# Zeroed matmuls as filler on TensorE in the loading phase, the first front and two attention steps of a fused audio tower

### What is the reference?

```python
h = tok(x, W, b)                       # einsum('bpf,df->bpd', patches, W) + b
h = h + attn(layernorm(h))             # 8 heads of 16: softmax(q k^T / 4) v, then Wo, bo
h = h + peer_ffn(layernorm(h))

def peer_ffn(x):                       # product keys
    q = (x @ W_q).reshape(b, n, 2, HEADS, DIM_KEY).transpose(2, 0, 1, 3, 4)
    sim = jnp.einsum('pbnhd,hkpd->pbnhk', q, keys)          # 2 x 8 heads x 64 keys
    sx, ix = jax.lax.top_k(sim[0], 16)
    sy, iy = jax.lax.top_k(sim[1], 16)
    all_scores = (sx[..., :, None] + sy[..., None, :]).reshape(b, n, HEADS, 256)
    scores, pk_idx = jax.lax.top_k(all_scores, 16)
    h = jnp.einsum('bnd,bnhkd->bnhk', x, down_embed[pk_idx])
    h = jax.nn.softmax(scores, axis=-1) * jax.nn.gelu(h, approximate=False)
    return jnp.einsum('bnhk,bnhkd->bnd', h, up_embed[pk_idx])
```

### What does the change do?

A tile `warm` of 128 x 512 is zeroed by VectorE as its first work. `keep_warm(n)` issues n float32 matmuls of 128 x 128 by 512 columns on it into the bank F1; nobody reads the results. Eight are issued before TensorE waits for the first loads. In step -1 two more follow each part of slots 0 and 1 (`front_tok`, `front_center`), and one follows each of slots 4 to 7, behind a wait for the copies of `w_sim`. In step 0 one is put into each of the 8 slots, and in step 1 into each of the slots 0 to 5, between the attention work and the other parts of the slot.

```diff
--- before.py
+++ after.py
@@ -94,6 +94,7 @@
         bq_odd = sb("bq_odd", [128, 1])
         bo_all = sb("bo_all", [128, 1])
 
+        warm = sb("warm", [128, 512])
         xT = sb("xT", [128, GB, 2, NSEG])
         hT = [sb(f"hT{i}", [128, COLS]) for i in range(2)]
         hR = sb("hR", [128, COLS])
@@ -159,6 +160,7 @@
         first_loaded = sem("first_loaded")
         ffn_loaded = sem("ffn_loaded")
         filled = sem("filled")
+        warm_filled = sem("warm_filled")
         wsim_ps = sem("wsim_ps")
         wsim_ready = sem("wsim_ready")
         bo_ps = sem("bo_ps")
@@ -428,6 +430,13 @@
                     if i % HEADS == HEADS - 1:
                         last.then_inc(wsim_ps, 1)
 
+            def keep_warm(n):
+
+                for _ in range(n):
+                    mm(F1[:], warm[:, 0:128], warm[:], start=True, stop=True)
+
+            pe.wait_ge(warm_filled, 1)
+            keep_warm(8)
             pe.wait_ge(first_loaded, N_FIRST)
 
             mm(CT[:, 0:1], w_att[:, 3, :], cols[:, COL_BV:COL_BV + 1], start=True, stop=True).then_inc(bo_ps, 1)
@@ -482,10 +491,17 @@
                         values(g, G, n - 1)
                     if n == 0 and has(G - 1):
                         values(g - 1, G - 1, 7)
+                    if G == 0 or G == 1 and n < 6:
+                        keep_warm(1)
                     for part in slot[n]:
                         part()
+                        if G == -1 and n < 2:
+                            keep_warm(2)
                     if n == 2 and G == -1:
                         fold_keys()
+                    if G == -1 and n > 3:
+                        pe.wait_ge(wsim_ready, 3)
+                        keep_warm(1)
 
             step.engine = pe
             steps(step)
@@ -823,6 +839,7 @@
                 at = slice(tiles[0], tiles[-1] + 1)
                 dve.reciprocal(rden[:, at, :], den[:, at, :]).then_inc(rden_ready, 1)
 
+            dve.memset(warm[:], 0.0).then_inc(warm_filled, 1)
             dve.memset(w_up[:], 0.0).then_inc(filled, 1)
             for v in vx:
                 last = dve.memset(v[:], 0.0)
```

### Where does the old version spend its time?

The page is one execution under the profiler, slowest core; times in us unless marked ns, Lnnn a source line. Parts: engine busy times, 40 slices in busy tenths (PEclk is TensorE's granted clock), DMA queues, the critical chain, the costliest instruction groups (busy, mean ns, idle before and its releaser), DMA issues.

```text
span 746.4 us, 18966 instructions
## 1 busy us (share of the span) xinstructions
PE 608.2 (81%) x4034; PEld 425.5 (57%) x4034; DVE 626.4 (84%) x5572; ACT 492.0 (66%) x1464; POOL 434.5 (58%) x972
## 2 busy tenths in 40 slices
PE   5999898888888888888898888888888889854322
PEld 4666666566666566666666656655666666533111
DVE  1111149999999999889989999989999998999995
ACT  2454757779787786867777778787587775662322
POOL 1010214485868677584857485857658483759484
PEclk9656979799999998989989899997799995785655
DMA  4000000001010100000010101010000000000000
GB/s 121 21 1 21 1 22 1 23 1 33 1 33 1 32 2 12 22 6 28 0 31 1 32 1 31 0 32 0 4 27 1 12 1 12 2 11 1 11 0 21
DMA packets 10059, 11.55 MB, mean 15 GB/s; under 512 B 1402, under 2 KB 7596, under 8 KB 9900
## 3 DMA queue, kind: packets, MB, share of 16 engines
q1 hardware_dynamic: 9964, 10.61, 4.9%
HBM read 7.59 MB, written 3.01 MB: 14 GB/s over the span
## 4 chain that ended last, share of the span: by engine, by line
PE 61%; ACT 14%; DVE 14%; issue 5%; POOL 4%; DMA 0%; ACTq 0%; SPq 0%; POOLq 0%; DVEq 0%
PE ps L327 13%; PE ps L396 9%; PE ps L285 8%; PE ps L335 7%; PE ps L348 7%; ACT probs L546 4%; DVE sims L744 4%; PE ps L359 3%; DVE best L742 3%; DVE best L747 2%; PE ps L313 2%; PE ps L304 2%; ACT L546 2%; ACT L598 2%; PE ps L292 2%
## 5 line engine op out<-in xcount | busy, mean ns | idle before, releaser
L744 DVE MATCH_REPLACE8 sims<-best,sims 128x64 f32<-128x64 f32 x768 | 152.3, 273 | 0.0
L327 PE MATMUL ps<-kT,q_even 32*92 32x92 f32 x512 | 98.8, 276 | 60.2 <-ACT probs L546 60.2
L776 DVE TENSOR_REDUCE negm<-ps 92x4 f32<-92x368 f32 x128 | 73.4, 578 | 87.3 <-PE ps L327 87.1
L914 POOL TENSOR_TENSOR cand<-best 128x32 f32<-128x32 f32 (+5 forms) x528 | 129.0, 281 | 28.4 <-DVE best L747 28.2
L396 PE MATMUL ps<-w_sim,xn2T 128*128 128x358 f32 x288 | 124.5, 547 | 7.2 <-ACT sims L593 6.6
L546 ACT ACTIVATE probs<-ps,negm 92x92 f32<-92x92 f32 x512 | 128.3, 336 | 2.6 <-DVE negm L776 2.4
L327 PEld LDWEIGHTS ps<-kT,q_even 32*92 32x92 f32 x512 | 66.4, 170 | 108.0 <-ACT probs L546 82.1
L747 DVE MAX8 best<-sims 128x8 f32<-128x64 f32 x768 | 105.2, 292 | 0.0
L593 ACT ACTIVATE sims<-ps 128x358 f32<-128x358 f32 x144 | 68.3, 477 | 54.8 <-PE ps L396 54.0
L742 DVE MAX8 best<-sims 128x8 f32<-128x64 f32 x768 | 103.8, 265 | 0.0
L744 DVE MATCH_VALUE_LOAD sims<-best,sims 128x8 f32 x768 | 103.5, 144 | 0.0
(11 more groups left out here) (107 smaller groups left out, 1337.5 us busy)
## 6 DMA issues: line engine op xcount, KB each, us to landing
xT<-x_dram SPq DMA_DIRECT2D x16, 372.0 KB, 3.0
out_dram<-out_sb SPq DMA_DIRECT2D x32, 64.0 KB, 1.5
out_dram<-out_sb SPq DMA_DIRECT2D x16, 56.0 KB, 1.7
qk<-qkpack_dram SPq DMA_DIRECT2D x1, 768.0 KB
w_tok<-wpack_dram SPq DMA_DIRECT2D x1, 256.0 KB, 2.7
w_att<-wpack_dram SPq DMA_DIRECT2D x1, 256.0 KB, 3.0
center<-wpack_dram SPq DMA_DIRECT2D x1, 64.0 KB, 2.6
ident<-wpack_dram SPq DMA_DIRECT2D x1, 64.0 KB, 2.7
```

Of the source, the lines that this page charges most:

```text
L327: last = mm(S[n % 2][0:NP, j * NP:(j + 1) * NP], q[r:r + 32, b * NP:(b + 1) * NP], kT[G % 2][r:r + 32, b * NP:(b + 1) * NP], start=True, s ...
L744: last = dve.match_replace(out=src, in_to_replace=best[:, t, p, h, 0:8], in_values=src, imm_value=TAKEN)
L776: dve.tensor_reduce(negm[:, n, :], S[n % 2][0:NP, 0:COLS].rearrange("p (j k) -> p j k", j=4), AX_X, ALU.max, negate=True).then_inc(max_rea ...
L914: last = tt(dst, sx, sy, ALU.add)
```

### How long did it take before?

| what | value |
|---|---|
| median of 3 runs | 750.15 us (743.17, 750.15, 757.1) |
| span of the profiled execution | 746.4 us |
| the profiled execution's own time | not listed apart from its span |
| mean granted TensorE clock | 0.830 |
| TensorE busy (matmul) | 608.2 us, 81% |
| VectorE busy | 626.4 us, 84% |
| ScalarE busy | 492.0 us, 66% |
| GpSimd busy | 434.5 us, 58% |

### What was expected?

It took a TensorE-ScalarE chain to bound the kernel until about 110 us, then VectorE to near the end. Late start +5, first step -8, next step -1, next front_tok -1 made -5: 745 us, 8 in 10 between 733 and 757.

### Faster or slower?

The kernel now needs 1.8% more time.

| | before | changed |
|---|---|---|
| median of 20 runs each | 750.14 us (736.63 to 757.94) | 758.88 us (750.68 to 764.64) |
| span of the profiled execution | 746.4 us | 757.5 us |
| mean granted TensorE clock | 0.830 | 0.844 |
| TensorE busy (matmul) | 608.2 us | 626.5 us |
| VectorE busy | 626.4 us | 627.5 us |

The changed kernel is slower: 8.7 us by the medians, a ratio of 1.018 (95% interval 1.0138 to 1.0223), which is 10 to 17 us; whether it is more than 2% stays open. Runs more than 1.5% above the fastest one of the same kernel are left out of the ratio, and both kernels spread by 2 to 3%, so ratio and medians can differ by some us. The mean clock rose and the time rose with it.

What follows compares the result with a forecast made beforehand.

Steps and rivals of the forecast that it cites:

- the fillers hold the clock in steps 0 and 1: First two attention steps: the step of 37.5 us was to run at full clock, where TensorE had been at 1.2 GHz.
- The strongest way to a loss that the prediction named: Fillers don't hold the clock; the 14 in two steps cost 1.7 us each without return: about 770 us; slower overall 0.05.
- a loading-phase filler costs little: Loading phase: eight fillers, 1.7 us each or 0.85 at full clock, end near 10 us; front_tok starts 4 to 5 late.
- the first attention step begins about 5 us late: Loading step: the w_sim wait and fillers between the first scores delay the first attention step to 32 us, +5 us.
- step 0 gives 8 us back: First attention step: at full clock, with fillers of 0.85 us per slot, it takes 29.3 us instead of 37.5, -8 us.
- step 1 gives 1 back: Second attention step: gains 2.4 us on front_tok and 2 at its end, pays about 3.5 for six fillers, -1 us.
- The 2 us forecast for the end of the step: End of the second attention step, where the clock had fallen before: a gain of 2 us.
- only the advance of VectorE's first top-k work counts: VectorE sets the pace from about 110 us; changes ahead gain only the advance of when it has its top-k work.
- The sum: Whole kernel: +5 -8 -1 -1 = -5 us, giving 745 us.
- The 1 us forecast behind it: Next front_tok, behind the second attention step: may save another 2 us, entered in the sum as -1 us.

### Why was the prediction wrong?

The prediction was 745 us, five under the kernel before. The changed kernel took 758.88 us, against 750.14.

**The main cause.** Most of the loss is made by one small part of the change: the wait of TensorE for the copies of w_sim, with the four fillers behind it, in the last slots of the loading step. Kernels with fewer groups show it. With only the first 4 of 16 groups worked, the kernel before took 259.25 us, the changed one 271.97, and the changed one without this wait and these four fillers 260.28, with ranges that don't overlap between the second and the third. The wait and the fillers were taken out together, so how they share the 11.7 us wasn't tried, and with all 16 groups taking them out wasn't tried either. The chain of waits shows what they do in the full kernel: the values projection, which started 0.04 us after the copy of q_odd, stands behind the copies of k and w_sim (1.55 us) and a filler of 2.08 us; three more fillers stand between it and the first attention step.

**That the fillers hold the clock in steps 0 and 1: right for step 0, not always for step 1.** The granted clock was 1.00 in the windows 40:60 and 60:80 of the changed kernel, where 40 to 69 us were at 0.50 before. The strongest way to a loss that the prediction named, fillers that don't hold the clock, isn't what happened. (Its price for that way, about 770 us, doesn't follow from its own terms: 750, 5 for the late start and 14 fillers of 1.7 make 779.) The Trainium skill, "TensorE: Matmul & The Clock Gate", Part 1, says that the throttled state is the default and that activity releases it. The trace agrees for the fillers; in the kernel before, TensorE was busy in all 10 us of the window 50:60 and stayed at 0.50.

**That a loading-phase filler costs little: about right.** Front_tok was to start 4 to 5 us late; it started 3.9 late (6.70 to 10.60), and front_tok took 2.60 instead of 5.01. (The prediction let the eight end near 10 us; three at 1.7 and five at 0.85 from 1.4 on make 10.8, and they ended at 10.5.)

**That the first attention step begins about 5 us late: the failed step, a term of the sum that was mis-sized.** It began 8.9 us late (29.38 to 38.25, by the start of its front_tok), and 9.1 late in the two kernels with 4 groups (27.77 to 36.91). The delay was 3.2 us at the q projection, as the fillers ahead of it make it, and 6.8 at the values projection behind the wait and one filler. Without the wait and its four fillers the step began at 32.96, 5.2 us late: the forecast had the size of the other fillers and next to nothing for this part. (Executions with the same early part differ here by 1 to 4 us: 27.8 to 31.4 in the five without fillers ahead of the step, 36.0 to 38.3 in the four with all of them.) Even its own prices give more: about 3 us up to the q projection, 1.5 for the wait and four fillers at 0.85, less the 1.6 us for which TensorE had waited for the first probabilities before (25.4 to 27.1), make about 6.4 (an estimate from these terms). The rest goes with the clock, which had fallen to 0.50 at 22.4 us and stayed there to 32.5: two of the four fillers took 2.08 and 1.71 us, the other two 1.06 each. Twelve fillers ahead of this point didn't prevent the fall. Why it fell there isn't shown; TensorE had just been idle for 0.57 us behind the matmuls of `fold_keys`. The values projection itself wasn't dearer than before (1.71 us, before 2.02).

**That step 0 gives 8 us back: 6.5 in this pair, 1.8 in the one with 4 groups.** From front_tok to front_tok it took 28.8 us instead of 35.3. The forecast's 29.3 from 37.5 was counted from the step's first scores, and so counted it is 30.9 from 37.6. The 28.8 came again in each kernel with these fillers (28.8 to 29.3), but the step without them varied: with 4 groups it took 30.5 us before and 28.8 changed.

**That step 1 gives 1 back: it cost 4.9 more in the profiled execution, and that isn't the rule.** It took 39.1 us instead of 34.2. Five of its six fillers lie behind the start of its front_tok; the chain shows that a slot with one is longer by 0.85 to 0.9 (3.99 us from scores to scores instead of 3.14), so they stood on the chain in full; five at that price are 4.3 to 4.5 us and not the 3.5 forecast. Front_tok gave back 2.4, as forecast. The 2 us forecast for the end of the step didn't come: its last two slots took 7.5 us, before 7.6, and ended at the half clock again. And the clock was lost once more: TensorE waited 1.92 us for ScalarE's exponentials at 81.2, and from 84 to 91 us it was at 0.50; the slot of the two projections took 6.95 us instead of 3.25, with a filler of 2.00 us in it. The same wait of 1.92 us in the kernel before (78.6 to 80.5) had left the clock at 1.00. Where the clock was kept, as in the changed kernel with 4 groups, in the one without the eight of the loading phase and in two others, step 1 took 34.0 us. Without fillers in step 1 it took 32.5 us (fillers in step 0 only), 32.7 and 34.0 (fillers ahead of step 0 only) and 34.2 and 37.0 (no fillers). So no run shows that the fillers of this step earn their price, while the two slowest executions with them lost the clock all the same. The same page of the Trainium skill, Part 1, says that the point of the transition varies from run to run, since the monitor doesn't start anew with the kernel. The trace agrees: the first eight fillers, the same in each kernel that has them, took 8.58 to 9.61 us in five executions, and behind the wait of step 1 the clock fell in some executions and not in others.

**That only the advance of VectorE's first top-k work counts: right in direction, too simple.** In the full kernel VectorE began it at 106.94 us instead of 99.64, 7.3 late, and the end was 11.1 late; VectorE's waits for scores grew from 17.7 to 24.0 us. With 4 groups it began 3.5 us earlier once the wait and its four fillers were gone, the profiled execution was 7.8 us shorter, and the median fell by 11.7. VectorE has row maxima among its selections in a fixed order, so when TensorE meets the half clock behind the start of step 2, VectorE stops too: between 132 and 153 us it was idle for 3.1 us with the clock at 0.51, and not at all at 0.74. This is read from one profiled execution of each; why the late start leads to the worse clock there stays open. With 16 groups an advance needn't arrive at all: with fillers in step 0 only, step 2 began 5.7 us early and that execution ended 4.7 us late.

**The sum.** At the start of step 2 the forecast was 4 us ahead and the measurement 7.3 behind: 3.9 from the late start, 1.5 from step 0, 5.9 from step 1. The 1 us forecast behind it came (front_tok of step 2 took 3.34 us, before 4.91). With 4 groups the same point was 4.3 behind: the late start came again (9.1), the cost of step 1 didn't. So the late start is the part that is shown, and the rest of the 7.3 is in part the luck of one execution.

### What carries over to other kernels?

Price each filler by what stands behind it in the engine's order, at the clock granted there: here the ones that stood on the chain cost their full length, and a semaphore wait that merely made their buffer safe delayed the chain before the first of them began. A kept clock isn't a gain by itself: the mean clock rose from 0.830 to 0.844 and the time by 8.7 us. When a loop spreads the total by 2%, cut the kernel to the part that the change touches; four groups of sixteen showed 12.7 us clear of the spread, where the full kernels didn't rank the variants. And read one execution's steps beside those of another with the same front: step 1 of the changed front took 39.1 us in one and 34.0 in the other.

### What was not expected of the hardware?

TensorE stayed at the half clock through 22 us without an idle gap (40 to 62 us of the kernel before, mostly matmuls of 92 columns; busy 10.00 of 10.00 in 50:60). A filler of 512 columns takes 0.86 us back to back (1.72 for two) but shows as 1.05 alone between score blocks at full clock, and as 1.71 to 2.08 at the half clock. The profile shows a granted clock of 1.00 for the first us even where the matmuls ran at half speed: front_tok of group 0 took 5.01 us in the kernel before, in windows that say 1.00, and 2.49 us at the full clock later on. The steps of the steady loop mostly come in two lengths, 38.0 and 40.8 us, and one kernel changes between them within an execution, with front_tok taking 2.56 us in the short ones and 4.2 to 4.5 in most of the long.
